# The ring of backward rows and its sign buffer, laid out column by column

**Profile.** One profiled execution on the slowest core, in us unless ns is written; L12 is line 12 of the kernel. 1 busy time (PEld: TensorE's weight loads), 2 busy tenths in 40 slices (PEclk: granted clock), 3 DMA queues, 4 the chain that ended last, 5 costly groups with the idle time before them and its releaser, 6 DMA issues.

```text
span 1487.8 us, 21239 instructions
## 1 busy us (share of the span) xinstructions
PE 1085.4 (73%) x4573; PEld 705.7 (47%) x4590; DVE 1273.2 (86%) x9613; ACT 598.6 (40%) x926; POOL 181.9 (12%) x191
## 2 busy tenths in 40 slices
PE   6879999846634434430223799899899899999998
PEld 4663343312211113330112456455465688888887
DVE  6689999999999999999999979779582688687673
ACT  4334544334233332210011455544562355555553
POOL 4000000000000000000000011001001234443342
PEclk9888999987867666565555778878878999999999
DMA  8337654546569887463201177477467001010001
GB/s 304 41 44 131 149 131 93 114 72 122 77 159 219 233 226 158 72 179 114 77 20 32 39 178 165 98 175 177 91 149 163 1 29 58 29 58 29 22 22 43
DMA packets 199105, 159.67 MB, mean 107 GB/s; under 512 B 149152, under 2 KB 154272, under 8 KB 195904
## 3 DMA queue, kind: packets, MB, share of 16 engines
q1 hardware_dynamic: 171728, 73.61, 24.0%
q0 software_dynamic: 8048, 42.49, 12.4%
q10 hardware_dynamic: 19200, 42.21, 8.5%
HBM read 80.84 MB, written 52.28 MB: 89 GB/s over the span
## 4 chain that ended last, share of the span: by engine, by line
DVE 51%; PE 33%; ACT 10%; issue 4%; DMA 1%; SPq 0%; POOL 0%; ACTq 0%; POOLq 0%; DVEq 0%
DVE rrow L1130 18%; PE ps L1006 16%; DVE rrow L1126 10%; PE ps L963 6%; DVE reg_b L1134 4%; DVE reg_b L1138 4%; DVE reg_b L1167 4%; DVE mrow L1123 4%; PE ps L951 4%; DVE reg_b L1171 3%; PE ps L988 2%; ACT slot L711 2%; ACT work L707 2%; ACT work L709 2%; PE ps L829 1%
## 5 line engine op out<-in xcount | busy, mean ns | idle before, releaser
L1167 DVE TENSOR_TENSOR_SCAN reg_b<-reg_b 128x33 fp8e4<-128x33 bf16 x1120 | 324.8, 290 | 55.8 <-PEq L967 53.7
L1130 DVE TENSOR_TENSOR_SCAN rrow<-mrow,rrow,reg_b 128x33 f32<-128x33 f32 x1120 | 320.2, 286 | 0.0
L872 PE MATMUL ps<-reg_a,reg_b 128*128 128x512 f32 x448 | 214.2, 622 | 17.1 <-ACT reg_b L613 16.3
L963 PE MATMUL ps<-reg_b,identb 128*128 128x128 f16 (+1 forms) x576 | 129.8, 399 | 130.9 <-ACT reg_b L727 82.8
L1123 DVE TENSOR_TENSOR mrow<-rrow 128x32 f32<-128x32 f32 x1120 | 216.1, 193 | 0.6
L1171 DVE STREAM_SHUFFLE reg_b<-reg_b 128x1 bf16<-128x1 bf16 x1120 | 169.6, 151 | 0.1
L1126 DVE STREAM_SHUFFLE rrow<-rrow 128x1 f32<-128x1 f32 x1120 | 169.4, 151 | 0.2 <-issue 0.2
L963 PEld LDWEIGHTS ps<-reg_b,identb 128*128 128x128 f16 x576 | 67.8, 120 | 192.0 <-issue 51.1
L872 PEld LDWEIGHTS ps<-reg_a,reg_b 128*128 128x128 f32 x448 | 83.8, 197 | 113.8 <-issue 97.9
L626 ACT ACTIVATE reg_b<-reg_b,magic 128x2048 bf16<-128x2048 f16 (+1 forms) x18 | 35.2, 1958 | 216.1 <-DVEq L1122 201.3
L951 PE MATMUL ps<-slot 128*128 128x512 f32 x384 | 112.3, 460 | 12.3 <-ACT slot L711 9.6
(11 more groups left out here) (158 smaller groups left out, 2155.7 us busy)
## 6 DMA issues: line engine op xcount, KB each, us to landing
reg_b<-in_ctx SPq DMA_DIRECT2D x16, 1024.0 KB, 8.8
d_scratch<-reg_b ACTq DMA_DIRECT2D x64, 256.0 KB, 4.7
part_scratch<-halves ACTq DMA_DIRECT2D x32, 512.0 KB, 5.8
slot<-part_scratch POOLq DMA_DIRECT2D x16, 1024.0 KB, 10.0
reg_b<-d_scratch SPq DMA_DIRECT2D x56, 256.0 KB, 7.6
reg_a<-etmp POOLq DMA_DIRECT2D x12, 1024.0 KB, 7.1
reg_a<-reg_b POOLq DMA_DIRECT2D x12, 1024.0 KB, 8.0
choice_scratch<-reg_b ACTq DMA_DIRECT2D x16, 528.0 KB, 5.5
```

The costliest lines, as they stand in the source:

```text
L872: pe.matmul(ps[q % 4][:, :], ctxT[n % 2][:, k, P * b:P * b + P], xnT[:, k, N * b + C * h:N * b + C * h + C], start=(k == 0), stop=False)
L963: last = pe.matmul(ps[k % 2][:, 0:2 * n].rearrange("p (q t) -> p q t", q=2), identb[:, :], both[:, :, at:at + n, 1 + j], start=(j == 0), s ...
L1130: dve.tensor_tensor_scan(rrow[:, r, 1:W + 2], mrow[:, r, :], dring[:, k % 2, t % TB, :], rrow[:, r, 0:1], ALU.min, ALU.add).then_inc(dve_s ...
L1167: dve.tensor_tensor_scan(ring_out[:, (t - 1) % RING, 1:W + 2], choice[:, t % RING, :], ring[:, t % RING, 1:W + 2], ring[:, t % RING, 0:1], ...
```

**Old kernel.**

- time, median of 3 runs: 1489.5 us (1489.11 to 1490.06)
- profiled execution, its own time: 1489.5 us
- span of the profiled execution: 1487.8 us
- mean granted TensorE clock: 0.806
- busy: PE / PE weight load / VectorE / ScalarE / GpSimd: 1085.4 / 705.7 / 1273.2 / 598.6 / 181.9 us
- chain that ended last, by engine: VectorE 51%, PE 33%, ScalarE 10%

**Reference program.**

```python
def _dtw_cost(D):                     # R[i,j] = D[i,j] + min(R[i-1,j], R[i,j-1], R[i-1,j-1])
    ...
def _align_one(small, large):         # small = ctx_1024[b], large = layernorm(x)[b]
    D = _pairwise_euclidean(small, large)
    R = _dtw_cost(D)
    i_idx, j_idx, valid = _backtrack(R, T_small, T_large)     # the path, from the last corner to the first
    contrib = small[i_idx] * valid[:, None].astype(small.dtype)
    return jnp.zeros((T_large, d)).at[j_idx].add(contrib)
x = x + vmap(_align_one)(ctx_1024, _layernorm(x, axis=-1))
x = x + _L0_ffn_ref(_layernorm(x, axis=-1), W_r, W_k, W_v, mu_r, mu_k)
```

**Modification.**

`ring`, `ring_out` and `left` keep their places and sizes, but the order of their two inner axes is swapped: element (slot t, column w) lay at t * (W + 2) + w and now lies at w * RING + t. Every access is rewritten for the new order. For the counting products the 64 elements of each run were 68 bytes apart and are now 2 bytes apart; for the scan on VectorE the 33 elements of the row that it reads and of the row that it writes were 2 bytes apart and are now 256 bytes apart (`choice`, its other operand, stays as it was). The sign activations read and write columns of 64 (or 63 and 1) slots instead of slots of 32 columns. The shuffle's target slot is written as `t + 1 - SKEW`, which is the slot `t - 2` of before.

```diff
@@ -177,9 +177,9 @@
 
 
         pitch = RING * (W + 2) // 2
-        ring = part(reg_b, 22720, pitch, "p (t w) -> p t w", BF16, t=RING)
-        ring_out = part(reg_b, 22720, pitch, "p (t w z) -> p t w z", FP8E4, t=RING, w=W + 2)[:, :, :, 1]
-        both = part(reg_b, 22720, 2 * pitch, "p (q t w) -> p q t w", FP16, q=2, t=RING)
+        ring = part(reg_b, 22720, pitch, "p (w t) -> p w t", BF16, t=RING)
+        ring_out = part(reg_b, 22720, pitch, "p (w t z) -> p w t z", FP8E4, t=RING, w=W + 2)[:, :, :, 1]
+        both = part(reg_b, 22720, 2 * pitch, "p (q w t) -> p q w t", FP16, q=2, t=RING)
         left = both[:, 1]
         cun = part(reg_b, 27072, 2 * UC * P, "p (q i) -> p q i", q=2)
 
@@ -487,9 +487,9 @@
             pool.wait_ge(turned_in_psum, TURN_X[5] + GT)
             after(pool.memset(part(reg_b, 22720, 2 * pitch), 0.0))
             r = (NT - 1) % RING
-            after(pool.memset(ring[:, r, 1:W + 2], GAIN))
+            after(pool.memset(ring[:, 1:W + 2, r], GAIN))
             for b in range(B):
-                q = ring[SEG * b:SEG * b + SEG, r, W + 1:W + 2]
+                q = ring[SEG * b:SEG * b + SEG, W + 1, r:r + 1]
                 after(pool.affine_select(out=q, in_=q, compare_op=ALU.not_equal, fill=-GAIN, base=1 - SEG,
                                          pattern=[[0, 1]], channel_multiplier=1))
             after(pool.memset(choice[:, :, W:W + 1], 0.0))
@@ -724,11 +724,11 @@
                 if i >= 2:
                     act.wait_ge(cnt_in_psum, i - 1)
                 if k % 2:
-                    act.activation(left[:, at:at + n, 1:W + 1], ring[:, at - 1:at - 1 + n, 1:W + 1], ACT.Sign)\
+                    act.activation(left[:, 1:W + 1, at:at + n], ring[:, 1:W + 1, at - 1:at - 1 + n], ACT.Sign)\
                        .then_inc(left_ready, 1)
                 else:
-                    act.activation(left[:, 0:1, 1:W + 1], ring[:, RING - 1:RING, 1:W + 1], ACT.Sign)
-                    act.activation(left[:, 1:n, 1:W + 1], ring[:, 0:n - 1, 1:W + 1], ACT.Sign).then_inc(left_ready, 1)
+                    act.activation(left[:, 1:W + 1, 0:1], ring[:, 1:W + 1, RING - 1:RING], ACT.Sign)
+                    act.activation(left[:, 1:W + 1, 1:n], ring[:, 1:W + 1, 0:n - 1], ACT.Sign).then_inc(left_ready, 1)
                 act.wait_ge(cnt_in_psum, i + 1)
                 if i:
                     act.wait_ge(cnt_rounded, 2 * i)
@@ -961,7 +961,7 @@
                     pe.wait_ge(cnt_rounded, 2 * (i - 1))
                 for j in range(W):
                     last = pe.matmul(ps[k % 2][:, 0:2 * n].rearrange("p (q t) -> p q t", q=2), identb[:, :],
-                                     both[:, :, at:at + n, 1 + j], start=(j == 0), stop=(j == W - 1))
+                                     both[:, :, 1 + j, at:at + n], start=(j == 0), stop=(j == W - 1))
                 last.then_inc(cnt_in_psum, 1)
                 pe.wait_ge(cnt_in_psum, i + 1)
                 pe.sem_inc(ring_free, 1)
@@ -1164,11 +1164,12 @@
                 if t % TB == 3 and k < NBLK - 1:
 
                     dve.wait_ge(ring_free, NBLK - 1 - k)
-                dve.tensor_tensor_scan(ring_out[:, (t - 1) % RING, 1:W + 2], choice[:, t % RING, :],
-                                       ring[:, t % RING, 1:W + 2], ring[:, t % RING, 0:1],
+                dve.tensor_tensor_scan(ring_out[:, 1:W + 2, (t - 1) % RING], choice[:, t % RING, :],
+                                       ring[:, 1:W + 2, t % RING], ring[:, 0, t % RING:t % RING + 1],
                                        ALU.max, ALU.mult).then_inc(dve_step, 1)
 
-                dve.stream_shuffle(ring[:, (t - 2) % RING, 0:1], ring[:, t % RING, W + 1:W + 2],
+                at = (t + 1 - SKEW) % RING
+                dve.stream_shuffle(ring[:, 0, at:at + 1], ring[:, W + 1, t % RING:t % RING + 1],
                                    [SEG - 1] + list(range(SEG - 1))).then_inc(dve_step, 1)
             dve.wait_ge(dve_step, 2 * NT)
             dve.sem_inc(bwd_block, 1)
```

**Outcome.** Change in run time: +1.1%.

The changed kernel takes 1506.13 us (median of 4 runs, 1505.4 to 1507.86) against 1489.38 us before: ratio 1.0108, 95% interval 1.0088 to 1.0128. It is slower by 17 us (1.1%). The profiled execution has a span of 1506.1 us, and the mean granted clock of TensorE is 0.822.

The account below looks back on a forecast made before the run. The prediction took a ScalarE and TensorE loop starving VectorE to bound the backward pass from block 12's count. Faster counts would remove the 53.7 us of stalls, VectorE then limiting: 54 us off, 1435 us, range 1420 to 1460 us.

Parts of the forecast that it names:

- The bound before: Backward pass from block 12's count: a ScalarE and TensorE loop starves VectorE, 53.7 us in nine stalls, some 13 us tail.
- the sum: Whole kernel: 54 us off, with VectorE as the limit once its 53.7 us of stalls go, giving 1435 us.
- The price of a count: 32 counting products on TensorE: 2 to 3.5 us a count instead of 7.43, over thirteen counts 52 to 70 us off.
- I expect most of a slower access to hide behind: VectorE's scan at 256-byte stride: its recurrence, 290 ns for 33 elements, hides most of the slower access.
- a few nanoseconds a step: VectorE's scan in the backward pass: the part of the slower access left unhidden, eating a little of the gain.
- The strongest way to the other side: Scan pays the counting products' stride price, some 45 ns a step or 50 us, part again for stores: about 1500 us; slower 0.12.

**Why the prediction was wrong.**

The main cause of the measured outcome is the scan's store. With its 33 elements 256 bytes apart, each scan on VectorE takes 367 ns in place of 290 ns, and VectorE is busy for 403 ns a step in place of 326 ns. Over 1120 steps that is 86 us, more than the 57 us that the quicker counting gave where it alone was changed. With the store alone put side by side and the reads left 256 bytes apart, the scan went back to 290 ns and the kernel took 1439.15 us, 67 us less than the changed kernel; with the read alone put side by side, the scan stayed at 367 ns and the kernel took 1508.58 us.

- **The bound before: right.** The prediction said that a loop of ScalarE and TensorE starved VectorE for 53.7 us, and that the counts were on it. With the ring untouched and only the 32 counting products reading columns side by side, the stalls fell to 6.0 us and the kernel to 1433.39 us, 57 us under the kernel before. The prediction had taken 54 us off and named 1435 us. That the two agree so closely is in part chance: the sum took off the stalls alone, while that run gained 48 us from first to last scan and 16 us in the tail, and lost 7 us in what follows.
- **The price of a count: nearly right.** The prediction said that a count with its columns side by side would take 2 to 3.5 us in place of 7.43. The changed kernel's last count takes 3.61 us, at a granted clock of 0.50, the lower of TensorE's two levels (1.2 GHz), after TensorE stood idle for 9.7 us. The last count of the run in which only the counts were changed takes 1.87 us, at a clock of 1.00 (2.4 GHz), right behind 4.76 us of other products. The rows of the counting products in a stretch (from:to in us, length, busy us and count of products, then of weight loads, granted clock, DMA share, GB/s), of the changed kernel:

```profile
1161.70:1165.40 3.70, 3.59 (x32) 3.33 (x32) 0.50 0.02 4
```

and of the run with only the counts changed:

```profile
1083.20:1085.10 1.90, 1.87 (x32) 1.70 (x32) 1.00 1.04 211
```

  Before, a count was busy for 7.37 us at a granted clock of 0.50, after TensorE stood idle for 13.8 us, and another for 7.41 us at 0.67, a mean over a stretch that had both levels. A clock a third higher made it no shorter, so the reads 68 bytes apart were the limit, not the clock (the second row was read without the weight loads):

```profile
824.03:831.40 7.37, 7.37 (x32) 3.83 (x32) 0.50 0.12 49
...
884.90:892.50 7.60, 7.41 (x32) 0.67 1.04 227
```

- **The step that failed: "I expect most of a slower access to hide behind" the recurrence of the scan.** In a scan each element needs the result of the one before it. The reasoning was that a scan which takes 290 ns for 33 elements, where a plain operation on 32 takes 193 ns (a row of the forward pass, on f32), is slow enough per element to cover a slower access. The read at 256 bytes cost nothing that shows; whether the recurrence covered it, or such a read costs VectorE nothing in any case, no run separates. For the store the step failed: 367 - 290 = 77 ns, or 2.3 ns for each of 33 elements. The prediction weighed "access" as one thing, allowed "a few nanoseconds a step" for it, and had no term for the store in its sum.
- **The strongest way to the other side**, a scan that pays for its stride what the counting products had paid, was priced at about 1500 us, near the 1506.13 us measured, but by the wrong operand: it charged 45 ns a step to the read and "part of that again" to the store, where the read cost nothing and the store 77 ns. That the time came near is luck. It got 12 chances in 100, and deserved more: the rows showed TensorE paying fourfold for strided columns (1.81 against 0.44 ns) and none of them showed a VectorE operand with its elements far apart.
- **The sum, mended.** VectorE's busy time rises by 86 us, its stalls fall by 54 us, so its last scan starts 32 us later. The tail from there to the end of the last count falls from 20 us to 6 us. 32 - 14 = 18 us, and the spans of the two profiled executions differ by 18.3 us. What follows the last count takes as long as before (340.3 and 340.7 us).
- **What of the layout costs.** With the ring in groups of 8 slots, columns side by side inside a group, a row's elements are 16 bytes apart, and the scan took the same 367 ns as at 256 bytes; in groups of 4 slots they are 8 bytes apart, and it took 296 ns. Storing whole bf16 elements in place of single bytes, 256 bytes apart, gave 368 ns. So it is not the distance beyond 16 bytes and not the single byte. The runs fit a price for each 16-byte piece of memory that a store enters anew, all but hidden when two elements share one. Distances between 8 and 16 bytes, or other alignments, were not tried, so that reading of the mechanism is argued; the numbers at 2, 8, 16 and 256 bytes are shown.

The Trainium skill, page "Advanced Engine Details and Errata", section "SBUF Cachelines", states that SBUF has 16-byte lines and that at least two hits on a line are needed to absorb the access latency. The store agrees at the distances tried (296 ns at 8 bytes, 367 ns at 16); the read of the scan does not show it (290 ns at 256 bytes), so here the measurement decides.

The layout in groups of 4 slots leaves nothing of the computation out and takes 1446.28 us against 1491.89 us before on its chip, ratio 0.9698 (0.9678 to 0.9718): most of the gain from counting, at a scan of 296 ns.

**What to carry to other kernels.**

A layout change moves a stride from one engine to another: price reader and writer apart, operand by operand, and give an unpriced strided store on the engine that will set the pace after the change a large chance. Look for the layout in between before choosing a side; here groups of 4 bf16 elements (8 bytes) served both the scan that writes rows and the products that read columns. An engine whose stalls are about to vanish becomes the bound, and from then on each nanosecond of its step counts as often as the step runs, here 1120 times.

**What the runs showed of the hardware that was not expected.**

VectorE's scan read 33 bf16 elements 256 bytes apart at no cost that shows (290 ns), while storing them that far apart cost 77 ns; storing bytes or whole elements made no difference (367 and 368 ns). Reads with a stride are not free on every engine: TensorE's products of 128 columns took 232 ns with the columns 68 bytes apart, and at the higher clock 62 ns side by side and 63 ns in runs of 8 bytes.

ScalarE pays too, where both its read and its store are strided. A sign of 32 elements takes 234 ns where they lie side by side (the run with only the counts changed), 264 ns at 8 bytes, 334 ns at 16 bytes and 346 ns at 256 bytes. The first and the last of these:

```profile
L731 ACT ACTIVATE reg_b<-reg_b 128x32 f16<-128x32 bf16 x9 | 2.1, 234 | 54.9 <-DVEq L1164 52.9 <-DVEq L1175 2.0
```

```profile
L730 ACT ACTIVATE reg_b<-reg_b 128x32 f16<-128x32 bf16 x9 | 3.1, 346 | 96.5 <-DVEq L1163 84.8 <-DVEq L1175 11.7
```

As with VectorE's store, 16 bytes cost nearly as much as 256. But 8 bytes are not nearly free here, as longer signs show: 512 elements 8 bytes apart take 1398 ns and 256 elements 16 bytes apart 1326 ns, where 1024 side by side take 1058 ns in the kernel before. In the order of groups of 4, groups of 8, before:

```profile
L732 ACT ACTIVATE reg_b<-reg_b 128x512 f16<-128x512 bf16 x8 | 11.2, 1398 | 0.0
```

```profile
L732 ACT ACTIVATE reg_b<-reg_b 128x256 f16<-128x256 bf16 x8 | 10.6, 1326 | 0.0
```

```profile
L727 ACT ACTIVATE reg_b<-reg_b 128x1024 f16<-128x1024 bf16 x1 | 1.1, 1058 | 13.0 <-DVEq L1163 13.0
```

Whether ScalarE's read or its store pays was not tried.
